# Moving a scan's addend pairs to PSUM and its waits to another engine

## The diff under test

- `gl` moves from SBUF to the two PSUM banks of `pre`, columns 64 to 127 of each, one bank a chunk.
- VectorE's scan waits for `gate_out` only. ScalarE's gate now waits for `leaked` of its chunk: after `gate_in` in chunk 0, ahead of it in chunk 1.
- ScalarE's wait for `h_added` goes behind the first gate of a block.
- In block 0 the four last float32 `z` products of the gate go from steps 0 to 3 to steps 3 to 6, in another order.
- GpSimd issues the add of the next block's `z_lo` ahead of that of `h`.
- In all steps of the last block, and from step 9 on in the block before it, TensorE does four more transposes of the identity into a bank of `mlp`, whose results nobody reads.

```diff
--- before.py
+++ after.py
@@ -54,7 +54,9 @@
         pre_gate = [[bank(f"pre_gate{p}{m}") for m in range(C)] for p in range(2)]
         mlp = [bank(f"mlp{m}") for m in range(C)]
         pre_bank = [bank(f"pre{c}") for c in range(C)]
-        pre = [pre_bank[c][:, 0:2 * B].rearrange("p (b j) -> p b j", j=2) for c in range(C)]
+        pre, gl = ([pre_bank[c][:, i * 2 * B:(i + 1) * 2 * B].rearrange("p (b j) -> p b j", j=2) for c in range(C)]
+                   for i in range(2))


         ident = sb("ident", [P, P])
@@ -114,7 +116,6 @@
         yT = sb("yT", [P, C, TOK])


-        gl = sb("gl", [P, C, B, 2])
         h_hi = sb("h_hi", [P, C, B], F16)
         h_lo = sb("h_lo", [P, C, B], F16)

@@ -245,13 +246,15 @@


             for n in range(LAST):
+                if n + 1 < LAST:
+                    pool.wait_ge(z_lo_made, 4 * (n + 1))
+                    pool.wait_ge(z_stored, 16 * (n + 1))
+                    pool.dma_start(out[n + 1], z_lo[:, :, :].rearrange("p c t -> p (c t)").bitcast(F32),
+                                   accum_op=ALU.add).then_inc(z_added, 16)
                 if n == 0:
                     pool.wait_ge(z_first_stored, 16)
                 else:
-                    pool.wait_ge(z_lo_made, 4 * n)
-                    pool.wait_ge(z_stored, 16 * n)
-                    pool.dma_start(out[n], z_lo[:, :, :].rearrange("p c t -> p (c t)").bitcast(F32),
-                                   accum_op=ALU.add).then_inc(z_added, 16)
                     pool.wait_ge(z_added, 16 * n)
                 pool.wait_ge(h_made, 2 * TB * (n + 1))
                 pool.dma_start(out[n], h_all[:, n % 2, :, :, :].rearrange("p c s b -> p (c s b)"),
@@ -358,6 +361,11 @@
                 made = z_lo_made if part == "hl" else z_hi_made
                 pe.wait_ge(made, 4 * (n - 1) + 2 * (2 - k))
                 parts_product(pre_gate[n % 2][m][:, :], wz_hi, wz_lo, z_hi[:, k, :], z_lo[:, k, :], m, k, part)
+            def keep_busy():
+                for _ in range(4):
+                    pe.transpose(mlp[1][:, 0:P], ident[:, :], ident[:, :])

             def side_work(s, n):
                 front, mid = n + 2 < NBLK, n + 1 < NBLK
@@ -416,10 +424,12 @@
                 if mid and s == 15:
                     gate_z(n + 1, 0, 0, "hl")
                     gate_z(n + 1, 1, 0, "hl")
-                if n == 0 and s < 4:
-
-                    pe.wait_ge(gate_out, 2 * s + s % 2 + 1)
-                    gate_z_f32(s % 2, s // 2, 1)
+                if n == 0 and s in (3, 4, 5, 6):
+                    pe.wait_ge(gate_out, 2 * s + (s - 3) % 2 + 1)
+                    gate_z_f32((s - 3) % 2, 1 - (s - 3) // 2, 1)
+                if n == LAST or (not front and s > 8):
+                    keep_busy()

             def step(n, s):
                 t = TB * n + s
@@ -588,8 +598,14 @@

             def gate_tanh(n, s):
                 for c in range(C):
+                    if c == 1:
+                        act.wait_ge(leaked, 2 * (TB * n + s) + c + 1)
                     act.wait_ge(gate_in, 2 * (TB * n + s) + c + 1)
-                    act.activation(gl[:, c, :, 0], pre_gate[n % 2][c][:, s * B:(s + 1) * B],
+                    if c == 0:
+                        act.wait_ge(leaked, 2 * (TB * n + s) + c + 1)
+                    act.activation(gl[c][:, :, 0], pre_gate[n % 2][c][:, s * B:(s + 1) * B],
                                    ACT.Tanh, scale=gate_scale).then_inc(gate_out, 1)

             def state_tanh(n, s):
@@ -669,10 +685,11 @@
             act.wait_ge(s_half, 1)
             act.reg_load(gate_scale, w_half[:, :].bitcast(I32))
             for n in range(NBLK):
-
-                wait(act, h_added[n % 2], 16 * (n // 2))
                 for s in range(TB):
                     gate_tanh(n, s)
+                    if s == 0:
+                        wait(act, h_added[n % 2], 16 * (n // 2))
                     early_side_work(s, n)
                     state_tanh(n, s)
                     side_work(s, n)
@@ -719,18 +736,18 @@

             def leak_h(c, state, n, s):

-                dve.scalar_tensor_tensor(gl[:, c, :, 1], state, leak_col[:, c:c + 1],
+                dve.scalar_tensor_tensor(gl[c][:, :, 1], state, leak_col[:, c:c + 1],
                                          zp[:, n % 2, c, s, :, 1], ALU.mult, ALU.add).then_inc(leaked, 1)

             def scan(n, s):
                 t = TB * n + s
                 for c in range(C):
                     dve.wait_ge(gate_out, 2 * t + c + 1)
-                    dve.wait_ge(leaked, 2 * t + c + 1)

                     dve.tensor_tensor_scan(pre[c].rearrange("p b j -> p (b j)"),
                                            zp[:, n % 2, c, s, :, :].rearrange("p b j -> p (b j)"),
-                                           gl[:, c, :, :].rearrange("p b j -> p (b j)"),
+                                           gl[c].rearrange("p b j -> p (b j)"),
                                            0.0, ALU.mult, ALU.add).then_inc(pre_made, 1)

             def rest_of_h(n, s):
```

## What the kernel has to compute

```python
def step(h, z_t):
    gate = jax.nn.sigmoid(h @ Wh.T + z_t @ Wz.T + b)
    h_new = jnp.tanh(h * leak + gate * z_t)
    return (h_new, h_new)
...
_, hs = jax.lax.scan(step, h_t, jnp.swapaxes(z, 0, 1))
...
x = x + _L0_cond_ref(...)
x = x + _L1_cond_ref(cond_1024, x, W, b, alpha)
```

## The kernel as it stood

| | |
|---|---|
| Median of three runs | 446.9 us (446.85 to 447.25) |
| Profiled execution: time, span | 447.24 us, 445.5 us |
| Busy share PE, PEld, DVE, ACT, POOL | 93%, 64%, 82%, 59%, 6% |
| TensorE's granted clock, last four of 40 slices, tenths | 7, 5, 5, 5 (9 in all others) |
| Chain that ended last: PE, DMA, ACT, DVE | 80%, 9%, 4%, 3% |
| One gate (L592), one scan (L731), one leak (L722) | 197, 287, 246 ns |

### Profiler output for the unedited kernel

The page is one execution under the profiler, slowest core; times in us unless marked ns, Lnnn a source line. Parts: engine busy times, 40 slices in busy tenths (PEclk is TensorE's granted clock), DMA queues, the critical chain, the costliest instruction groups (busy, mean ns, idle before and its releaser), DMA issues.

```text
span 445.5 us, 13381 instructions
## 1 busy us (share of the span) xinstructions
PE 414.9 (93%) x4475; PEld 286.7 (64%) x4491; DVE 363.5 (82%) x1833; ACT 264.4 (59%) x1736; POOL 28.3 (6%) x39
## 2 busy tenths in 40 slices
PE   6999999999999999999999999999999999998643
PEld 3447767666676767666776767667676767676432
DVE  3274888888888888888888888888888888888776
ACT  2023666666766566666666566666766666666443
POOL 2000001010100101010100101010101001010000
PEclk9999999999999999999999999999999999997555
DMA  7960225333243535343243535343232536150301
GB/s 272 422 282 1 97 94 92 102 56 72 75 88 96 96 96 92 100 67 75 70 79 96 96 96 96 97 80 100 47 78 85 93 95 97 49 94 5 49 1 48
DMA packets 11451, 42.64 MB, mean 96 GB/s; under 512 B 1491, under 2 KB 2166, under 8 KB 10358
## 3 DMA queue, kind: packets, MB, share of 16 engines
q0 software_dynamic: 4176, 15.21, 20.9%
q1 hardware_dynamic: 7200, 26.58, 17.4%
q10 hardware_dynamic: 6, 0.00, 0.0%
HBM read 18.19 MB, written 23.59 MB: 94 GB/s over the span
## 4 chain that ended last, share of the span: by engine, by line
PE 80%; DMA 9%; ACT 4%; DVE 3%; issue 2%; SPq 1%; POOL 0%; DVEq 0%; POOLq 0%; ACTq 0%
PE mlp L296 21%; PE pre_gate L432 16%; PE pre_gate L438 13%; PE mlp L330 11%; PE pre_gate L296 11%; PE mlp L271 6%; DMA w<-in_W 4%; DMA out<-z_lo 4%; DVE pre L731 3%; ACT h_hi L599 2%; ACT gl L592 2%; PE pre_gate L346 1%; SPq L190 1%; PE pre_gate L330 0%; DVE z_lo L716 0%
## 5 line engine op out<-in xcount | busy, mean ns | idle before, releaser
L731 DVE TENSOR_TENSOR_SCAN pre<-zp,gl 128x64 f32<-128x64 f32 x512 | 123.6, 287 | 50.7 <-ACT gl L592 50.4
L432 PEld LDWEIGHTS pre_gate<-h_hi,wh_part 128*128 128x128 f16 x2040 | 80.1, 97 | 94.0 <-ACT h_hi L599 89.3
L599 ACT ACTIVATE h_hi<-pre 128x32 f16<-128x32 f32 x512 | 97.3, 198 | 60.7 <-DVE pre L731 60.2
L432 PE MATMUL pre_gate<-h_hi,wh_part 128*128 128x32 f16 x2040 | 106.3, 180 | 20.8 <-ACT h_hi L599 19.6
L592 ACT ACTIVATE gl<-pre_gate 128x32 f32<-128x32 f32 x512 | 74.0, 197 | 85.1 <-PE pre_gate L438 79.4
L722 DVE SCALAR_TENSOR_TENSOR gl<-h_all,leak_col,zp 128x32 f32<-128x32 f32 x510 | 104.1, 246 | 0.0
L600 ACT ACTIVATE h_all<-pre 128x32 f32<-128x32 f32 x512 | 95.7, 191 | 0.0
L438 PE MATMUL pre_gate<-h_lo,wh_part 128*128 128x32 f16 x1020 | 87.0, 183 | 0.6 <-DVE h_lo L740 0.5
L740 DVE TENSOR_TENSOR h_lo<-h_all,h_hi 128x32 f16<-128x32 f32 x510 | 80.3, 185 | 2.5 <-ACT h_all L600 2.5
L296 PE MATMUL mlp<-xT,down 128*128 128x512 f32 x120 | 67.9, 650 | 2.8 <-DMA xT<-in_x 2.8
L438 PEld LDWEIGHTS pre_gate<-h_lo,wh_part 128*128 128x128 f16 x1020 | 58.0, 98 | 7.6 <-DVE h_lo L740 0.9
(11 more groups left out here) (120 smaller groups left out, 408.3 us busy)
## 6 DMA issues: line engine op xcount, KB each, us to landing
xT<-in_x SPq DMA_DIRECT2D x16, 512.0 KB, 4.1
w<-in_W SPq DMA_DIRECT2D x8, 1024.0 KB, 15.8
out<-h_all POOLq DMA_DIRECT2D x15, 512.0 KB, 5.3
out<-z_hi SPq DMA_DIRECT2D x14, 512.0 KB, 4.9
out<-z_lo POOLq DMA_DIRECT2D x14, 512.0 KB, 8.7
wT<-in_Wt SPq DMA_DIRECT2D x1, 512.0 KB, 10.9
out<-yT SPq DMA_DIRECT2D x1, 512.0 KB, 2.6
down<-in_down SPq DMA_DIRECT2D x1, 256.0 KB, 2.8
```

The source lines that it names most:

```text
L432: pe.matmul(pre_gate[n % 2][m][:, s * B:(s + 1) * B], wh_part[:, w, k, m * P:(m + 1) * P], h_hi[:, k, :], start=False, stop=False, skip_gr ...
L599: act.activation(h_hi[:, c, :], pre[c][:, :, 1], ACT.Tanh, scale=0.5).then_inc(hi_made, 1)
L731: dve.tensor_tensor_scan(pre[c].rearrange("p b j -> p (b j)"), zp[:, n % 2, c, s, :, :].rearrange("p b j -> p (b j)"), gl[:, c, :, :].rear ...
```

## A guess before measuring

Bound by a loop through four engines, one turn per time step, not by any engine's throughput. 446.9 - 6 (loop) - 0.5 (block 0) + 1 (transposes) gives about 441.5 us, range 434.5 to 449.0 us.

## Measured

The kernel now needs 1.7% less time.

The changed kernel took 439.38 us (median of 4 runs, 438.86 to 439.98), the kernel before 447.07 us beside it: a ratio of 0.9831, 95% interval 0.9817 to 0.9845. The medians differ by 7.7 us.

What follows compares the result with a forecast made beforehand.

Steps and rivals of the forecast that it cites:

- the main mechanism: Mid-kernel loop through four engines: the gate writes PSUM instead of SBUF and the scan reads its addend there, saving time.
- The loop's saving: Four-engine loop, mainly from gate to scan: 15 to 30 ns a step saved, 4 to 8 us, taken as 6.
- One of the scan's two waits goes: VectorE's scan in the loop: one wait fewer, one of three places touched; no size of its own.
- ScalarE's new wait for the leak: ScalarE's gate in the loop: should cost little unless VectorE writes PSUM more slowly; slower case some 20 ns a step.
- Moving the last gate products of block 0 to later steps: First steps of block 0, where gates lie 1.76 us apart: a gain under 0.5 us.
- The transposes added near the end to keep TensorE busy: Last one and a half blocks: win half a microsecond if the clock returns, otherwise lose 2 to 4 us; taken +1.
- relieves a wait that rarely binds: The earlier `z_lo` add, away from the loop: it relieves a rarely binding wait; no size given.

Runs made afterwards that it cites:

- the smaller parts undone: The changed kernel with the wait for `h_added` ahead of a block's first gate again, `z_lo` added behind `h`, no added transposes: 442.80 us, ratio 0.9909.

## Review

### Why the prediction was right

The forecast was 441.5 us and faster; 439.38 us were measured. Both the direction and the main mechanism were right. The main cause of the gain is that the addend pairs (the gate's tanh and the leak term, which the scan reads together) lie in PSUM instead of SBUF: the common step (the mean time from one gate to the next, the few longer steps left out) fell from 1541 to 1517 ns, which over 255 steps is 6.3 of the 8.5 us of span. With the addend pairs put back in SBUF and all else as changed, the step was 1540 ns and the kernel took 445.86 us; with pairs in PSUM and the scan's removed wait put back, the step stayed at 1517 ns and the time was 440.87 us.

Point by point:

- **The loop's saving was forecast at 15 to 30 ns a step, 4 to 8 us.** It is 24.7 ns, 6.3 us. That it fell inside the range is partly luck: no row of the kernel before shows ScalarE writing PSUM, and the range was only an estimate. Where in the step the saving lies, by the mean start of each link over the steps between 100 and 380 us whose rows stand apart:

| ns | gate to scan | scan to h_hi | h_hi to h_lo products | these to next gate |
|---|---|---|---|---|
| before | 234 | 333 | 629 | 346 |
| after | 214 | 331 | 633 | 341 |
| pairs back in SBUF | 232 | 336 | 627 | 348 |
| PSUM, scan's wait put back | 215 | 331 | 631 | 343 |
| SBUF, old waits | 233 | 334 | 628 | 347 |

  Some 20 ns of it lie between gate and scan. The gate itself, which now writes PSUM, is 15 ns shorter (197 to 182 ns); the rest of the step's saving is spread in shifts of a few ns, among them the scan's 287 to 283 ns. What the gate's write and the scan's read are worth each was not tested apart. The Trainium skill (ScalarE: Activation LUTs, Step-by-step: what each stage is for) calls PSUM ScalarE's lower-latency destination; the trace agrees, with 182 against 197 to 200 ns for a tile of 128x32.
- **"One of the scan's two waits goes" (that for the leak) was counted among what may save.** It saves nothing in the common step: with SBUF pairs the step was 1540.4 ns without that wait and 1540.9 ns with it, with PSUM pairs 1516.6 and 1516.7 ns. Outside it the removal counts: with the wait put back the kernel took 440.87 us, some 1.5 us more than changed. In the trace 0.9 us of that lie in single steps at fixed places (last section), and 0.5 us in one step that the transposes held up, which need not come from the wait.
- **ScalarE's new wait for the leak was forecast to cost little, unless the leak became much slower.** Right for the common step: the leak rose only from 246 to 252 ns, and with pairs in SBUF the step was the same whether ScalarE waited for the leak or not.
- **Moving the last gate products of block 0 to later steps was forecast to win up to 0.5 us.** It wins nothing: two steps at the block's start with 0.22 and 0.23 us too much became three, steps 4 to 6, with 0.18 to 0.25 us. With pairs in SBUF and the waits of scan and gate as before, and these products moved, block 0 had 1.61 us of extra (what its steps have over the common one), against 1.48 us before. That the changed kernel shows 0.43 us less there only says that its first gate waits for the leak and so starts late: from the start of VectorE's last work on `zp` ahead of that step to the first scan it is 2.62 us both before (42.80 to 45.42 us) and after (42.49 to 45.11 us).
- **The transposes added near the end to keep TensorE busy were forecast as 1 us to the bad.** In the changed kernel's trace they are nearly even, so this term was too large: the last two blocks have 0.42 us of extra, against 0.47 us before. They bring the clock back from 1.2 GHz, but at that clock a step is only 0.016 us longer, and four of them at that clock (1.09 us, against 0.64 us) can hold up a step: with pairs in SBUF one step of 2.21 us came from that, and with the scan's wait put back one of 2.01 us. Over the four kernels with transposes the extra of the last two blocks was 0.18 to 1.11 us. No run leaves out the transposes alone.
- **The step of the forecast that failed is that the earlier add of `z_lo` to the output "relieves a wait that rarely binds", and that block borders had no price at all.** In the traces they are worth 0.8 and 0.9 us, 1.7 us together. The step into a block had 0.07 us over the common one before and nothing after; with ScalarE's wait for `h_added` (an earlier block's add of `h` to the output) ahead of the block's first gate again, 0.06 us came back. Of the 1.62 us of other mid-block extra before, about 0.8 us stood where `z_lo` waits for the last add to land (0.27, 0.17 and 0.34 us); after, there is none. Rows of the kernel before: a border's leak and gate, 0.44 us apart instead of 0.37 us within a block, the last of the three waits, and its group on the page.

```profile
144.56 0.41 DVE L722 SCALAR_TENSOR_TENSOR gl<-h_all,leak_col,zp 128x32 f32<-128x32 f32 x2
...
145.00 0.29 ACT L592 ACTIVATE gl<-pre_gate 128x32 f32<-128x32 f32 x2 [0.30 <-PE pre_gate L438]
...
205.04 0.42 DVE L716 TENSOR_TENSOR z_lo<-zp,z_hi 128x256 fp32r<-128x256 f32 x1 [0.26 <-DMA out<-z_lo]
```

```profile
L716 DVE TENSOR_TENSOR z_lo<-zp,z_hi 128x256 fp32r<-128x256 f32 x60 | 24.4, 407 | 0.6 <-DMA out<-z_lo 0.4
```

  The 0.4 us of the group are only the idle time of VectorE that the DMA ended, not what the loop lost.

The sum of the two traces: 6.3 (step) + 0.9 (borders) + 0.8 (`z_lo`) + 0.5 (the rest) = 8.5 us. The rest is not a gain of the parts that were priced: 0.3 us of it is an earlier start of the loop (the work on `zp` named above starts between 42.16 and 42.89 us in the six kernels), 0.3 us shorter stalls at the fixed places, and the moved products cost 0.2 us. Against 6.5 - 1 = 5.5 us forecast, the two underpriced items are 1.7 us and the transposes 1 us. By whole times the parts apart from the pairs and the two waits for the leak are less certain: with pairs in SBUF and these waits as before, the kernel took 446.19 us against 447.24 us before, a gain of 1 us.

### What to carry to other kernels

In a loop where four engines hand a small tile to each other, the time is the sum of latencies, and a change of buffer is worth what it takes off the links, times the number of turns: 24.7 ns a step, 15 of them in one ACTIVATE of 182 instead of 197 ns, were 1.4% of this kernel. A wait that is already fulfilled may cost nothing at one place (the scan's for the leak, in the common step) and 60 to 70 ns at another (for `h_added`, ahead of a block's first gate), so price it by the step where it stands. Why the two differ was not tested. List the steps that are longer than the common one: before this change 13 borders and three waits for `z_lo` held 1.7 us that no large row of the page showed.

### What the runs showed of the hardware that was not expected

- VectorE paid nothing to read PSUM at this size, and little to write it: its scan of 128x64, one addend from PSUM, took 283 ns against 287 ns from SBUF; the leak of 128x32 into PSUM took 252 to 254 ns against 246 ns.
- A few steps have 0.12 to 0.25 us over the common one at fixed places of the program, and the places go with the engine that holds one wait more in each step. With the wait for the leak on VectorE (before, and with pairs in SBUF and the old waits) they are in blocks 4, 5, 9 and 13; with it on ScalarE (changed, with pairs back in SBUF alone, and with the smaller parts undone) in blocks 2, 6, 10 and 14; with it on both, at both sets of places, which is the 0.9 us that this kernel has over the changed one in blocks 1 to 13. Two such places, before and after:

```profile
152.94 0.73 DVE L731 TENSOR_TENSOR_SCAN pre<-zp,gl 128x64 f32<-128x64 f32 x2 [0.19 <-ACT gl L592]
```

```profile
201.90 0.18 ACT L608 ACTIVATE pre<-pre_gate 128x32 f32<-128x32 f32 x1 [0.51 <-PE pre_gate L448]
202.12 0.69 DVE L748 TENSOR_TENSOR_SCAN pre<-zp,pre 128x64 f32<-128x64 f32 x2 [0.16 <-ACT pre L608]
202.30 0.18 ACT L608 ACTIVATE pre<-pre_gate 128x32 f32<-128x32 f32 x1 [0.21 <-issue]
```

  In the first the second scan came late (two in 0.73 instead of 0.48 us), in the second the second gate, 0.40 us after the first instead of 0.10 us, released by nothing that the profile shows. The kept traces tie these stalls to the loading of instructions: on queue 14, of kind instruction, a packet of 8 KB comes about every 12 us, and behind 27 of the 28 stalls of the six kernels such a packet starts 1.0 to 1.5 us after the gate that opens the long step (for the two steps shown at 154.06 and 203.19 us; the exception, before, came 4.4 us after). Most such packets come without a stall, and no run changes the loading alone, so a break in the supply is likely and not shown. The Trainium skill (Runtime: NRT & Kernel Launch, Instruction fetch mechanics) says that instructions stream in blocks and that the cost of crossing one is mostly hidden; that most packets come without a stall agrees, and if these are crossings, a few cost 0.12 to 0.25 us here.
- With the transposes the granted clock came back from 0.50 (418 to 424 us, TensorE busy for all 6.00 us) to 0.98 in mid-block; in the kernel without them and with the smaller parts undone it stayed at 0.50 from 404 to 437 us. But at half the clock this step lost only 16 ns of 1517. In that kernel TensorE was busy for only 10.92 of the last 23.10 us.
